# Cross-attention and expert layer on one core: U filled on the quarters of the array, K of the second pair moved between the halves of G, and the shares of the engines laid out anew

## The edit

- U is computed by 64 by 64 matmuls, four of which lie on different quarters of the array: the rows by the parity of the head, the columns by the chunk. V is then kept plainly, in one copy per bank instead of two, and the zeroing of the padded copy goes away. The heads are laid out in another order in G and U for this.
- K for batch elements 2 and 3 is filled between the two halves of G for 0 and 1, into the banks of the scores. Halves of these banks now change hands one by one.
- The two exponentials of the best two router values are written to PSUM instead of SBUF.
- VectorE weighs four banks of tile 5 and five of tile 6, where it had three; ScalarE weighs the fewer.
- The lists of all engines are put in a new order; that of the last two tiles is written out, the additions of GpSimd follow the number of banks, and the last sums are joined in another order.

The diff, cut; the new orders of VectorE, ScalarE and GpSimd are left out, TensorE's is shown.

```diff
-DVE_MERGED = 1
+
+
+
+VECTOR_BANKS = {5: (1, 3, 6, 7), 6: (1, 3, 5, 6, 7), 7: (1, 3, 5, 7)}
 
 
 def dve_chunks(j):
-
-    return (3, 6, 7) if j < NT - 1 else (1, 3, 5, 7)
+    return VECTOR_BANKS.get(j, (3, 6, 7))
+
+
+def act_chunks(j):
+    return [c for c in range(EC) if c not in dve_chunks(j)]
...
+def of_u(b):
+    return [("U", b, r) for r in range(2)]
...
 JOBS = [job for step in (
-    of_k(0), of_g(0, 0), of_g(0, 1), of_v(0),
-    [("U", 0, 1)], [("U", 1, 1)], [("K", 2, 0)], [("K", 2, 1)], [("U", 0, 0)], [("V", 2, 1)], of_g(2, 1),
-    [("V", 2, 0)], [("U", 1, 0)], of_g(2, 0), of_f(0, 0, 1, 2, 3, 4, 5, 6, 7),
+    of_k(0), of_g(0, 0), of_g(0, 1), [("V", 0, 1)], [("V", 2, 0)], [("V", 0, 0)], [("V", 2, 1)], of_g(2, 1),
+    of_u(0), of_u(1), of_g(2, 0), of_f(0, 0, 1, 2, 3, 4, 5, 6, 7),
     *(of_f(j, 0, 1, 2, 3, 4, 5, 6, 7) for j in range(1, NT))) for job in step]
 
-IN_SIM = {("U", 2, 0): 4, ("U", 2, 1): 4, ("U", 3, 0): 4, ("U", 3, 1): 4}
+IN_SIM = [
+    [("K", 2, 0), ("S", 0), ("S", 1), ("S", 2), ("S", 3), ("U", 2, 0), ("U", 3, 0), ("S", 4), ("S", 5), ("S", 6),
+     ("S", 7)],
+    [("K", 2, 1), ("S", 0), ("S", 1), ("S", 2), ("S", 3), ("U", 2, 1), ("U", 3, 1), ("S", 4), ("S", 5), ("S", 6),
+     ("S", 7)],
+]
+
+IN_ACT = [(j, m) for j in range(NT) for m in range(len(act_chunks(j)))]
 TURNS = [(j, c) for j in range(NT) for c in range(EC)]
 PLACE = {job: n for n, job in enumerate(JOBS)}
-FILLS = [job for job in (*JOBS, *IN_SIM) if job[0] != "F"]
+FILLS = [job for job in (*JOBS, *IN_SIM[0], *IN_SIM[1]) if job[0] not in "FS"]
...
+        e12_ps = misc_ps[:, E:E + 2]
...
+            return g[:, b:b + 2, half * BANK:(half + 1) * BANK].rearrange("p b (g h k) -> p b g h k", g=2, h=2)[:, :, :, head, :]
...
+            return ps[:, :].rearrange("p (b g k) -> p b g k", b=2, g=2)
...
+            def take_sim(job, half):
+
+                turn = IN_SIM[half].index(job)
+                if turn:
+                    before = IN_SIM[half][turn - 1]
+                    if before[0] == "S":
+                        pe.wait_ge(shifted, before[1] + 1)
+                    else:
+                        pe.wait_ge(copied[before], 1)
+
             def fill_k(b, half):
-                take(("K", b, half))
                 if b == 0:
+                    take(("K", b, half))
                     if half == 0:
                         pe.wait_ge(ld["ctx"], 16)
                     pe.wait_ge(ld[f"wk{half}"], 16)
+                else:
+                    take_sim(("K", b, half), half)
...
-                        mm = nc.tensor.matmul(bank_of(("G", b, half, head))[:, q * P:(q + 1) * P],
+                        mm = nc.tensor.matmul(bank_of(("G", b, half, head))[:, :].rearrange("p (b c k) -> p c b k", b=2, c=4)[:, q],
...
-            def fill_u(b, half):
-                job = ("U", b, half)
-                if job in IN_SIM:
-                    pe.wait_ge(shifted, IN_SIM[job])
-                    if b == 3 and IN_SIM[job] == IN_SIM["U", 2, half]:
-                        pe.wait_ge(copied["U", 2, half], 1)
-                else:
-                    take(job)
-                pe.wait_ge(copied["V", b // 2 * 2, half], 1)
-                if b == 0:
+            def fill_u(b):
+
+
+                for r in range(2):
+                    if ("U", b, r) in IN_SIM[r]:
+                        take_sim(("U", b, r), r)
+                    else:
+                        take(("U", b, r))
+                for half in range(2):
+                    pe.wait_ge(copied["V", b // 2 * 2, half], 1)
+                if b <= 1:
                     pe.wait_ge(ld["wo"], 16)
-                ps = bank_of(job)
-                for q in range(4):
-                    c = 4 * half + q
-                    mm = nc.tensor.matmul(ps[:, q * P:(q + 1) * P], vt_bd[:, c, b, :], wo_sb[:, c, :],
-                                          start=True, stop=True)
-                mm.then_inc(filled[job], 1)
+                for g in range(4):
+                    for k in range(2):
+                        for r in range(2):
+                            rows = slice(r * DH, (r + 1) * DH)
+                            mm = nc.tensor.matmul(bank_of(("U", b, r))[k * M:(k + 1) * M, g * P:(g + 1) * P],
+                                                  vt[rows, 2 * g + k, b, :], wo_sb[rows, 2 * g + k, :], start=True, stop=True)
+                            if g == 3 and k == 1:
+                                mm.then_inc(filled["U", b, r], 1)
 
             def scores(i, s):
                 b = i // TB
-                if i and s == 0:
-                    pe.wait_ge(shifted, i)
-                if i == 0 and s == 0:
-                    pe.wait_ge(rested["G", 0, 1, 1], 1)
-                if i == 2 * TB and s == 0:
-                    pe.wait_ge(rested["G", 2, 0, 1], 1)
-                if i == 4 and s == 0:
-                    pe.wait_ge(copied["U", 3, 0], 1)
-                    pe.wait_ge(copied["U", 3, 1], 1)
+                take_sim(("S", i), s)
+                if i % (2 * TB) == 0:
+                    for head in range(2):
+                        pe.wait_ge(rested["G", b, s, head], 1)
                 if i % 4 == 0 and s == 0:
...
+            def sum_bank(m):
+
+                n = in_act(EC * NT) - SUMMED_BY_PE + m
+                pe.wait_ge(act_weighed, n + 1)
+                for q in range(EB):
+                    mm = nc.tensor.matmul(attn_ps[:, 0:D], ident[:, :], abuf[n % len(abuf)][:, q * D:(q + 1) * D],
+                                          start=(m == 0 and q == 0), stop=(m == SUMMED_BY_PE - 1 and q == EB - 1))
+                if m == SUMMED_BY_PE - 1:
+                    mm.then_inc(banks_summed, 1)
 
             pe.wait_ge(zeros_ready, 1)
...
+            fill_k(0, 0)
+            fill_k(0, 1)
+            fill_g(0, 0)
+            fill_k(2, 0)
+            fill_k(2, 1)
+            fill_g(0, 1)
+            fill_v(0, 1)
             scores(0, 0)
             scores(0, 1)
-            fill_u(0, 1)
-            fill_u(1, 1)
-            fill_k(2, 0)
-            fill_k(2, 1)
+            fill_v(2, 0)
+            fill_v(0, 0)
+            fill_v(2, 1)
+            fill_g(2, 1)
             scores(1, 0)
             scores(1, 1)
-            fill_u(0, 0)
-            fill_v(2, 1)
-            fill_g(2, 1)
+            fill_u(0)
             turn_attn(0, 0)
             scores(2, 0)
             scores(2, 1)
             turn_attn(0, 1)
-            fill_v(2, 0)
+            fill_u(1)
             attend(0)
+            fill_g(2, 0)
+            scores(3, 0)
             turn_attn(1, 0)
-            scores(3, 0)
+            turn_xn(0)
             scores(3, 1)
             turn_attn(1, 1)
-            fill_u(1, 0)
-            turn_xn(0)
-            fill_g(2, 0)
             router(0)
-            ffn(0, 0, 1)
-            fill_u(2, 0)
-            fill_u(2, 1)
+            ffn(0, 0, 1, 2)
+            turn_attn(2, 0)
+            ffn(0, 3)
             attend(1)
-            ffn(0, 2, 3, 4, 5)
-            fill_u(3, 0)
+            ffn(0, 4)
+            fill_u(2)
+            ffn(0, 5, 6)
             turn_xn(1)
-            fill_u(3, 1)
-            ffn(0, 6)
+            ffn(0, 7)
+            fill_u(3)
             router(1)
-            turn_attn(2, 0)
-            ffn(0, 7)
-
-            for i, tile0, tile1, tile2 in steps(4):
-                ffn(i - 3, 0)
-                if tile2:
-                    turn_attn(i - 2, 1)
-                ffn(i - 3, 1, 2)
-                if tile2:
-                    attend(i - 2)
-                ffn(i - 3, 3)
-                if tile0:
-                    scores(i, 0)
-                    scores(i, 1)
-                ffn(i - 3, 4)
-                if tile2:
-                    turn_xn(i - 2)
+
+            for i in range(4, NT):
+                ffn(i - 3, 0, 1)
+                turn_attn(i - 2, 1)
+                ffn(i - 3, 2)
+                scores(i, 0)
+                attend(i - 2)
+                ffn(i - 3, 3, 4)
+                scores(i, 1)
                 ffn(i - 3, 5, 6)
-                if tile1:
-                    turn_attn(i - 1, 0)
-                if tile2:
-                    router(i - 2)
+                turn_xn(i - 2)
                 ffn(i - 3, 7)
-            sum_banks()
+                turn_attn(i - 1, 0)
+                router(i - 2)
+
+            ffn(5, 0)
+            turn_attn(6, 1)
+            ffn(5, 1, 2)
+            attend(6)
+            ffn(5, 3, 4, 5)
+            turn_xn(6)
+            ffn(5, 6)
+            turn_attn(7, 0)
+            router(6)
+            ffn(5, 7)
+            ffn(6, 0)
+            turn_attn(7, 1)
+            ffn(6, 1)
+            attend(7)
+            ffn(6, 2, 3, 4, 5)
+            turn_xn(7)
+            ffn(6, 6)
+            router(7)
+            ffn(6, 7)
+            ffn(7, 0, 1, 2, 3, 4, 5, 6, 7)
+            sum_bank(0)
+            sum_bank(1)
...
```

(282 more changed lines are left out.)

154 lines of the change are left out of this document (30 added, 124 removed).

## The program it belongs to

```python
def layernorm(x): return (x - mean(x)) / sqrt(var(x) + 1e-5)

# x (4, 256, 128), ctx (4, 64, 128), all float32
h = layernorm(x)
q, k, v = h @ Wq, ctx @ Wk, ctx @ Wv             # 16 heads of 64
attn = softmax(q @ k.T / 8)                      # per head, over 64 keys
x = x + (attn @ v) @ Wo
h = layernorm(x)
p = softmax(h @ router_w.T)                      # 32 experts
w = p where p is one of the two largest, else 0
x = x + sum over e of (h * w[:, e]) @ expert_weights[e]
```

## Baseline

| | value |
|---|---|
| time, median of 3 runs (lowest to highest) | 122.08 us (121.52 to 122.49) |
| time of the profiled execution | 122.69 us |
| span in the profile | 120.9 us |
| busy over the span: TensorE, VectorE, ScalarE, GpSimd | 109.1, 95.8, 88.7, 86.5 us |
| stretch 12 to 18 us: TensorE, VectorE busy; granted clock | 6.00, 4.11 of 6 us; 0.76 |
| stretch 18 to 42 us: TensorE, VectorE, ScalarE, GpSimd busy; clock | 22.43, 22.71, 17.61, 14.03 of 24 us; 1.00 |
| stretch 48 to 90 us: the same | 41.50, 37.91, 36.91, 37.26 of 42 us; 1.00 |
| stretch 90 to 113 us: the same | 19.76, 16.57, 17.88, 21.06 of 23 us; 1.00 |
| product of two exponentials with the scale (line 629), 8 times: least, median, most | 292, 316, 2237 ns |

### Its profile

The page is one execution under the profiler, slowest core; times in us unless marked ns, Lnnn a source line. Parts: engine busy times, 40 slices in busy tenths (PEclk is TensorE's granted clock), DMA queues, the critical chain, the costliest instruction groups (busy, mean ns, idle before and its releaser), DMA issues. The chain is left out here.

```text
span 120.9 us, 2318 instructions
## 1 busy us (share of the span) xinstructions
PE 109.1 (90%) x680; PEld 92.6 (77%) x680; DVE 95.8 (79%) x294; ACT 88.7 (73%) x269; POOL 86.5 (72%) x81
## 2 busy tenths in 40 slices
PE   6965999999995999999999999999999699969890
PEld 6954989979885888888887878869787486856680
DVE  0257849988999988889989997997999739449972
ACT  4128438499881889998996997899699786974950
POOL 7500024906698069949997997998899799799990
PEclk9999599999999999999999999999999999999999
DMA  3999970000000000000000010000000000000000
GB/s 88 259 323 394 417 316 19 0 0 0 0 5 3 3 0 0 5 0 0 0 22 0 0 33 0 0 24 1 0 0 22 0 5 24 0 0 24 0 15 29
DMA packets 3756, 6.14 MB, mean 51 GB/s; under 512 B 672, under 2 KB 1952, under 8 KB 3744
## 3 DMA queue, kind: packets, MB, share of 16 engines
q1 hardware_dynamic: 3600, 5.74, 13.6%
q10 hardware_dynamic: 144, 0.26, 0.7%
HBM read 5.47 MB, written 0.52 MB: 50 GB/s over the span
## 5 line engine op out<-in xcount | busy, mean ns | idle before, releaser
L877 ACT ACTIVATE abuf_sb<-slot_ps,wt 128x128 f32<-128x128 f32 x156 | 44.1, 392 | 7.3 <-DVE wt L644 3.7
L437 PE MATMUL slot_ps<-we_hi,xt_hi 128*128 128x512 f32 x64 | 27.7, 433 | 0.7 <-DVE acc L668 0.7
L668 DVE SCALAR_TENSOR_TENSOR acc<-slot_ps,wt,acc 128x128 f32<-128x128 f32 x84 | 24.9, 342 | 2.2 <-PE slot_ps L439 2.2
L439 PE MATMUL slot_ps<-we_hi,xt_lo 128*128 128x512 f32 x64 | 25.3, 395 | 0.0
L438 PE MATMUL slot_ps<-we_lo,xt_hi 128*128 128x512 f32 x64 | 25.2, 394 | 0.0
L1010 POOL TENSOR_TENSOR prob<-prob,rsum_h 128x1024 f32<-128x1024 f32 x8 | 15.2, 1902 | 4.7 <-DVE rsum_h L579 4.5
L410 PEld LDWEIGHTS misc_ps<-u_sb,at 128*128 128x128 f32 x128 | 15.0, 192 | 4.7 <-issue 4.6
L410 PE MATMUL misc_ps<-u_sb,at 128*128 128x128 f32 x128 | 16.0, 278 | 2.4 <-DVE wt L644 2.1
L437 PEld LDWEIGHTS slot_ps<-we_hi,xt_hi 128*128 128x128 f32 x64 | 12.2, 191 | 2.8 <-DVE acc L668 1.1
L439 PEld LDWEIGHTS slot_ps<-we_hi,xt_lo 128*128 128x128 f32 x64 | 12.0, 188 | 2.9
L438 PEld LDWEIGHTS slot_ps<-we_lo,xt_hi 128*128 128x128 f32 x64 | 12.1, 190 | 1.5
(11 more groups left out here) (84 smaller groups left out, 225.0 us busy)
## 6 DMA issues: line engine op xcount, KB each, us to landing
we_sb<-in_we SPq DMA_DIRECT2D x4, 512.0 KB, 8.3
wq_sb<-in_wqT SPq DMA_DIRECT2D x2, 256.0 KB, 5.0
x<-in_xT SPq DMA_DIRECT2D x2, 256.0 KB, 7.5
x_in<-in_x SPq DMA_DIRECT2D x2, 256.0 KB, 7.4
wv_sb<-in_wv SPq DMA_DIRECT2D x1, 512.0 KB, 8.0
wo_sb<-in_wo SPq DMA_DIRECT2D x1, 512.0 KB, 8.8
out<-x_in SPq DMA_DIRECT2D x8, 64.0 KB, 1.6
wk_sb<-in_wk ACTq DMA_DIRECT2D x1, 256.0 KB, 3.3
```

The source lines that it names most:

```text
L437: nc.tensor.matmul(o, xt_hi[:, j % 2, :], we_hi[:, w], start=True, stop=False)
L439: nc.tensor.matmul(o, xt_lo[:, j % 2, :], we_hi[:, w], start=False, stop=True).then_inc(ffn_ready, 1)
L668: ins = nc.vector.scalar_tensor_tensor(chain, y, w, before, ALU.mult, ALU.add)
L877: ins = nc.scalar.activation(abuf[n % len(abuf)][:, q * D:(q + 1) * D], bank_of(("F", j, c))[:, q * D:(q + 1) * D], ACT.Copy, scale=wt[:, ...
```

## A guess before measuring

TensorE was taken to bound the kernel from 12 us to nearly the end. Gains of 1.9 + 0.8 + 1.2 + 0.3 + 1.3 = 5.5 us, less 0.5 us for new waits, gave 117.1 us, range 114.6 to 120.0 us.

## Timing with the edit

The kernel now needs 4.2% less time.

The changed kernel takes 116.56 us (116.55 to 116.83, four runs) against 121.80 us (121.02 to 122.49) of the kernel before: a ratio of 0.958, with a 95% interval of 0.951 to 0.964. The profiled execution took 116.56 us, with a span of 114.8 us.

What follows compares the result with a forecast made beforehand.

Steps and rivals of the forecast that it cites:

- The exponentials in PSUM: Tile 0's product of 2.24 us, before TensorE's 1.56 us weight wait, should cost about 0.35 us from PSUM: 1.2 us gained.
- U on the quarters: U, 1.95 us per batch element: quarters double the instructions; 0.3 us gained over all four elements, uncertain in sign.
- K in the gap and the clock: Between G's halves, before the first scores: filling TensorE's 1.90 us wait saves 1.9 us later, plus 0.8 us from the clock.
- The long middle: From 48 to 90 us TensorE stands still for only 0.5 of 42 us, so no reordering there can win much.
- The end: TensorE's 2.2 us wait for the normalised tile: more chunks before the transpose and fewer ScalarE and GpSimd banks return 1.3 us.
- New waits: In the engines' queues laid out anew: a loss of 0.5 us, taken off the summed gains.

## Looking back

### Why the prediction was right, and which of its terms were not

The time forecast was 117.1 us, within 114.6 to 120.0; 116.56 us was measured. The sum came out well because terms that were too large (K in the gap with the clock, the end) stood beside terms that were too small (the exponentials, U); that it came within 0.6 us is in part luck.

**The main cause** is two parts of the change: the two router exponentials read from PSUM, and U (V times Wo) on the quarters of the array. With both undone, and all new lists, K in the gap and the new banks kept, the kernel took 120.12 us: 3.56 of the 4.84 us between 121.40 and 116.56 us were gone. What is left, 1.28 us, belongs to the lists, the place of K and the banks together; of it only the banks (0.24 us) and K (0.41 us, in the kernel before) were tried alone.

**The exponentials in PSUM: mechanism right, size too small.** The prediction read the product of 2.24 us in tile 0, which ended at 38.74 us with GpSimd's subtractions at 38.71, as a wait for GpSimd, and counted 1.2 us. This edit alone brought the kernel before from 121.35 to 118.92 us, 2.4 us. The wait of attend in tile 1 went (1.58 us of its stage); what the prediction left out is that the product is in every tile's chain of weights, and 0.7 us more came from the tiles behind. In the kernel before all eight products ended within 0.03 us of the end of a GpSimd operation, although seven of them took only 0.29 to 0.49 us. With the new lists the product from SBUF meets a GpSimd operation later in nearly every tile (794 ns at the median, against 219 from PSUM), and putting the exponentials back in the changed kernel cost 1.36 us, all of it behind the first tiles. The Trainium skill, page "SBUF — State Buffer", section "Who interferes with whom", says that a VectorE operation such as tensor_scalar in a two-port mode and GpSimd's operations lock each other out of a shared pair of ports for a whole instruction. The traces agree on the lock: the held products ended within 0.03 us of the end of the GpSimd operation, for example at 38.74 us against 38.71 in the kernel before, and at 34.95 and 46.17 us against 34.93 and 46.15 with the exponentials put back; the mode of the product no trace shows.

**U on the quarters: counted far too small.** The prediction counted 0.3 us for four elements, uncertain in sign: it had no row for quarters, only G, whose 16 records on half arrays take 1.16 us, and at that pace the 32 records of U would have taken 2.3 us. The quarters ran faster: 32 records in 1.10 us, where the 16 whole ones take 1.95 us, so 0.85 us less for each of four elements. U put back on the whole array, with V's padded copies, cost 1.72 us: in the trace 0.82 us ahead of attend in tile 0 and 1.03 us behind it. It is the length of U that costs: from one start to the next, U of elements 1, 2 and 3 took 1.78, 1.71 and 1.78 us instead of 1.03, 1.04 and 1.04 (2.16 us more; the work between them was 0.3 us shorter), and ScalarE's padded copies of V held TensorE only ahead of element 0, for 0.48 us that fell into a wait. The saving of the first element does not count: it turns into a longer wait for the probabilities, 1.58 us instead of 0.23. The Trainium skill, page "TensorEngine Tiling (Array Packing)", section "Key Properties", says that different tiles of the array can load weights and multiply in parallel. The 34 ns for a record on quarters, beside 122 ns for a whole one, agree.

**K in the gap and the clock: 2.7 us counted, 0.4 us found.** This is the step that failed. The prediction took 1.9 us of K's work off a path that it held to be TensorE's, and 0.8 us of the clock's loss back; it named VectorE as a limit but took nothing off for it. K moved alone into the gap, in the kernel before, brought 121.35 to 120.94 us, with an interval that ends at no change. TensorE was busy there, but the softmax of the first tiles and the later wait for the weights set the pace: TensorE got two new waits for the softmax, 0.59 and 0.74 us, its attend of tile 0 started only 0.21 us earlier than with the old lists at full clock, and the wait for the weights stayed at 1.57 us. The low clock belongs to some executions: the kernel before with only the exponentials moved to PSUM, which does not touch this stretch, had its first scores at 13.09 us instead of 14.97, with a gap still there (1.23 us instead of 1.90) and the clock at 1.00. In five of twenty runs of the kernel before the mean granted clock was 0.983 to 0.985, and they took some 1.2 us more than the others (122.43 and 121.25 us at the median); with K in the gap none of ten runs had it. So K in the gap gives mostly a narrower spread, 0.9 us instead of 2.5 us from the fastest to the slowest run.

**The long middle: right in kind.** TensorE's own work sets the pace there, 40.19 us for four tiles where it was 41.07. The 0.88 us come from the lists and the exponentials together: with the exponentials in SBUF and all the new lists the stretch took 41.12 us, and with the exponentials in PSUM and the old lists 40.86 us.

**The end: 1.3 us counted, 0.7 us found,** 26.78 to 26.06 us from the experts of tile 5 to the sums of the banks; the stretch behind the sums grew by 0.27 us. The waits of 2.2 us for the normalised tile fell to nothing there as forecast, but VectorE, which had three more banks, held TensorE for 0.80 and 0.77 us instead of 0.68 once. The old split of the banks, put back alone in the changed kernel, cost only 0.24 us (116.80 us), so the three additions of GpSimd that it saves were not what the end waited for, although the chain of waits of the kernel before runs through them. With the exponentials back in SBUF the stretch took 26.49 us, so 0.43 of its 0.72 us are theirs.

**New waits: 0.5 us counted;** 1.58 us for the probabilities and 0.47 us for the first normalised tile appeared on TensorE. The first costs less than it shows, since U of element 0 would have filled it.

**What stays open:** how the last 0.6 us (1.28 less 0.41 and 0.24, which were measured in different kernels and need not add) divide among the reordered lists, which were not tried one by one; and what K in the gap is worth in the changed kernel, where it was not taken out. That the 1.72 us of U come from the quarters and not from the copies of V is read from the trace; no run changed the one without the other.

### What to carry to other kernels

A tiny VectorE operation that shows one very long instance should be set beside GpSimd's timeline: where its end falls on the end of a GpSimd operation, moving its input to PSUM is a cheap edit (here 2.4 us for one), and it frees every list from having to steer around GpSimd. Work taken out of a busy TensorE pays only where TensorE is what the next engine waits for: U of four elements was shortened by 0.85 us each, and the one that stood ahead of a softmax wait gave nothing. Before a low clock or a gap is counted as gain, more than one execution should be looked at: here the first scores came 1.9 us later in the one trace, while the move that filled the gap was worth 0.4 us of the median.

### What the runs showed of the hardware that was not expected

- A product of 128 by 2 values took 2.24 us, ten times its 0.22 us, while one GpSimd operation ran, and 0.23 to 1.12 us from SBUF in the lists that were laid out anew; from PSUM it took 0.20 to 0.22 us in every tile.
- Fp32 matmuls on four quarters need 1.10 us for 32 records, 34 ns each, where those on halves need 1.16 us for 16, 73 ns each, and whole ones 122 ns (each the quotient of the row's time and its records).
- Up to the first scores the same lists ran at a clock of 0.50 or of 1.00 from 12 to 14 us, after TensorE had been busy for 0.10 or for 0.77 of the 2 us from 8 to 10 us. By the levels of the clock, 0.50 is 1.2 GHz and 1.00 is 2.4 GHz.
